# An expert stage whose rows GpSimd fetches and scatters tile by tile, by a table of slots that TensorE builds

### Which function is being tuned?

```
logits = x2 @ gate_w + gate_b              # 16 experts
top 2 experts, share = softmax of their two logits
y = sum over the two: share * (relu(x2 @ w1[e] + b1[e]) @ w2[e] + b2[e])
out = layer_norm(x2 + y) * gamma + beta (+ a residual kept earlier)
```

### What does the change do?

`finish` also stores `xn`, once normalized, to `x2_rows` in DRAM in node order (5 plain DMAs of 640 KB on SP, behind the loads of `w2`; SP waits for them at its end). `pass_one` writes no zeros to the rows of the expert tiles any more: 17 transfers less.

`experts` starts with a table. For slot (tile, partition) it holds the code `2 * node + choice + 1`, and 0 in an empty slot. VectorE splits each of the 50 columns of `place` in partition (`place & 127`) and tile (`place >> 7`), makes one-hot matrices of both (a group of 5 columns: 5x66, 5x128, and 5x66 multiplied by the code), and TensorE multiplies them, 50 matmuls of 128x128 by 128x66 that add up in one PSUM bank. Two tables of indices come from it: `come` (the node whose row a slot fetches; 0 where empty) and `go` (the row `2 * node + choice` of `back_rows` to which it is scattered; one of 4x128 spare rows where empty).

In the loop GpSimd fetches each tile's rows from `x2_rows` by `come` and scatters each result by `go`; rows and results have rings of 4 (before 3 and 2). SP loads `w1` and `b2` alone, and ScalarE stores nothing. After the loop `back_rows` is in node order, and SP loads it with 5 plain DMAs (2 KB to a node, 1.3 MB each) instead of 50 gathers.

```diff
@@ pass_one, sync
-            zeros = [... for n, count in (("typed2", TT), ("sent", NT)) for lo in range(0, count, 4)]
+            zeros = [... for n, count in (("typed2", TT),) for lo in range(0, count, 4)]
@@ finish, sync, behind the loads of w2
+            for g in range(NB // G5):
+                sp.wait_ge(s_x2, (g + 1) * G5)
+                sp.dma_start(x2_d[g * G5 * P:(g + 1) * G5 * P, :].rearrange("(b p) d -> p b d", p=P), xn[:, group(g), :]).then_inc(s_x2st, 16)
             sp.wait_ge(s_w2, 16 * EXPERTS)
+            sp.wait_ge(s_x2st, 16 * (NB // G5))
@@ experts, sync
-                if t == 0:
-                    sp.wait_ge(s_sent, 16 * TOP * NB)
-                wait(sp, s_turned, t - SENT + 1)
-                sp.dma_start(row[i], sent_d[t * P:(t + 1) * P, :]).then_inc(s_row[i], 16)
...
+            for i in range(ROWS):
+                sp.wait_ge(s_store[i], 16 * len(range(i, NT, ROWS)))
+            for g in range(NB // G5):
+                rows = back_d[g * G5 * P * TOP:(g + 1) * G5 * P * TOP, :]
+                sp.dma_start(back[:, g * G5:(g + 1) * G5, :, :].rearrange("p b c d -> p b (c d)"),
+                             rows.rearrange("(b p c) d -> p b (c d)", p=P, c=TOP)).then_inc(s_back[g], 16)
@@ experts, gpsimd
-            for c in range(TOP):
-                for b in range(NB):
-                    pool.indirect_dma_start(out=sent_d, out_offset=...(place[:, c, b:b + 1]), in_=xn[:, b, :]).then_inc(s_sent, 16)
-            for i in range(2):
-                pool.wait_ge(s_store[i], 16 * (NT // 2))
-            for b in range(NB):
-                for c in range(TOP):
-                    pool.indirect_dma_start(out=back[c][:, b, :], in_=back_d, in_offset=...(place[:, c, b:b + 1])).then_inc(s_back[b // G5], 16)
+            def fetch(t):
+                i = t % ROWS
+                wait(pool, s_turned, t - ROWS + 1)
+                pool.indirect_dma_start(out=row[i], in_=x2_d, in_offset=...(come[:, t:t + 1])).then_inc(s_row[i], 16)
+            pool.wait_ge(s_table, 1)
+            for t in range(ROWS):
+                fetch(t)
+            for t in range(NT):
+                pool.wait_ge(s_ycopy, t + 1)
+                pool.indirect_dma_start(out=back_d, out_offset=...(go[:, t:t + 1]), in_=y[t % ROWS]).then_inc(s_store[t % ROWS], 16)
+                if t + ROWS < NT:
+                    fetch(t + ROWS)
@@ experts, scalar
-            relu(0)
             for t in range(NT):
-                if t + 1 < NT:
-                    relu(t + 1)
-                store(t)
+                relu(t)
@@ experts, vector, ahead of the loop
+            ... 8 small instructions on 128x50 and less: key, lo, hi, code
+            for k in range(FIVES):          # 10
+                u, q = k % 2, slice(k * G5, (k + 1) * G5)
+                wait(dve, s_slot, k - 1)
+                have = link.post(nc.vector.tensor_tensor(hi_hot[u], bc(iota[:, 0:NT], 1, G5), bc(hi[:, q], 2, NT), ALU.is_equal))
+                nc.vector.tensor_tensor(lo_hot[u], bc(iota[:, 0:P], 1, G5), bc(lo[:, q], 2, P), ALU.is_equal)
+                link.until(have)
+                nc.vector.tensor_tensor(hi_hot[u], hi_hot[u], bc(code[:, q], 2, NT), ALU.mult).then_inc(s_hots, 1)
+            ... 6 small ones on 128x66 (dump), then
+            dve.wait_ge(s_slot, FIVES)
+            ... 6 small ones on 128x66: slot <- psS, come, go; the last .then_inc(s_table, 1)
@@ experts, vector, take(t)
-                wait(dve, s_store[t % 2], 16 * (t // 2))
+                wait(dve, s_store[t % ROWS], 16 * (t // ROWS))
@@ experts, tensor, ahead of the loop
+            for k in range(FIVES):
+                pe.wait_ge(s_hots, k + 1)
+                for i in range(G5):
+                    mm = nc.tensor.matmul(psS[:, 0:NT], lo_hot[k % 2][:, i, :], hi_hot[k % 2][:, i, :], start=..., stop=...)
+                mm.then_inc(s_slot, 1)
```

More of the change, by code:

```diff
@@ L1362, in _ @@
             wa = a["L0_gnn_Wa"]
-            zeros = [(dr[n], lo, min(lo + 4, count)) for n, count in (("typed2", TT), ("sent", NT)) for lo in range(0, count, 4)]
+            zeros = [(dr[n], lo, min(lo + 4, count)) for n, count in (("typed2", TT),) for lo in range(0, count, 4)]
             def side_load(k):
@@ L1819, in finish @@
     WA, big, agg = kp["WA"], kp["big"], xn
-    part_d, f2_d, mix_d, typed_d, typed2_d, typed_out_d = (dr[n] for n in ("part", "f2", "mix", "typed", "typed2", "typed_out2"))
+    part_d, f2_d, mix_d, typed_d, typed2_d, typed_out_d, x2_d = (dr[n] for n in ("part", "f2", "mix", "typed", "typed2", "typed_out2", "x2"))
     R2 = T2 * P
@@ L1913, in finish @@
         s_w2 = sem("s_w2")
+        s_x2st = sem("s_x2st")
         s_dve = sem("s_dve")
@@ L2312, in experts @@
         b2row = [room(D) for _ in range(SENT)]
-        row = [room(D) for _ in range(SENT)]
+        row = [room(D) for _ in range(ROWS)]
         rowT = [room(2, P) for _ in range(2)]
         hT = [room(FC, P) for _ in range(2)]
-        y = [room(D) for _ in range(2)]
+        y = [room(D) for _ in range(ROWS)]
         gamma, beta = room(D), room(D)
@@ L2321, in experts @@
         b1 = sb("b1", [EXPERTS, FF])
+        early = carver(second.rearrange("p b d -> p (b d)"))
+        lo, hi, code = (early(TOP * NB) for _ in range(3))
+        lo_hot = [early(G5, P) for _ in range(2)]
+        hi_hot = [early(G5, NT) for _ in range(2)]
+        slot, none, dump = (early(NT) for _ in range(3))
+        key = sb("key", [P, 2, TOP * NB], I32)
+        come = sb("come", [P, NT], I32)
+        go = sb("go", [P, NT], I32)
         psT = [ps(f"psT4{i}", [P, 4, P])[:, 0:2, :] for i in range(2)]
@@ L2331, in experts @@
         s_b1T = sem("s_b1T")
-        s_sent = sem("s_sent")
-        s_row = [sem(f"s_row{i}") for i in range(SENT)]
+        s_hots = sem("s_hots")
+        s_slot = sem("s_slot")
+        s_table = sem("s_table")
+        s_row = [sem(f"s_row{i}") for i in range(ROWS)]
         s_w1 = [sem(f"s_w1{i}") for i in range(SENT)]
@@ L2341, in experts @@
         s_ycopy = sem("s_ycopy")
-        s_store = [sem(f"s_store{i}") for i in range(2)]
+        s_store = [sem(f"s_store{i}") for i in range(ROWS)]
         s_back = [sem(f"s_back{g}") for g in range(NB // G5)]
@@ new lines, in _ @@
+            for c in range(TOP):
+                have = link.post(nc.vector.tensor_scalar(code[:, c * NB:(c + 1) * NB], iota[:, 0:NB], 2.0 * P, slot[:, 0:1], ALU.mult, ALU.add))
+            link.until(have)
+            link(nc.vector.tensor_scalar(code[:, NB:TOP * NB], code[:, NB:TOP * NB], 1.0, None, ALU.add))
+            for k in range(FIVES):
[3 more added lines that the diff above has]
+                nc.vector.tensor_tensor(lo_hot[u], bc(iota[:, 0:P], 1, G5), bc(lo[:, q], 2, P), ALU.is_equal)
+                link.until(have)
+                nc.vector.tensor_tensor(hi_hot[u], hi_hot[u], bc(code[:, q], 2, NT), ALU.mult).then_inc(s_hots, 1)
@@ new lines, in _ @@
+            link(nc.vector.tensor_scalar(dump, iota[:, 0:NT], 0.25, -0.375, ALU.mult, ALU.add))
+            link(nc.vector.tensor_scalar(none, dump, MAGIC, None, ALU.add))
+            link(nc.vector.tensor_scalar(none, none, -MAGIC, -4.0, ALU.add, ALU.mult))
+            link(nc.vector.tensor_tensor(dump, iota[:, 0:NT], none, ALU.add))
+            link(nc.vector.tensor_scalar(dump, dump, float(P), pidx[:, :], ALU.mult, ALU.add))
+            link(nc.vector.tensor_scalar(dump, dump, 2.0 * NP + 1, None, ALU.add))
@@ new lines, in _ @@
+            dve.wait_ge(s_slot, FIVES)
+            link(nc.vector.tensor_copy(slot, psS[:, 0:NT]))
+            link(nc.vector.tensor_scalar(come[:, :], slot, -1.0, 0.0, ALU.add, ALU.max))
+            link(nc.vector.tensor_scalar(come[:, :], come[:, :], 1, None, ALU.arith_shift_right))
+            link(nc.vector.tensor_scalar(none, slot, 0.5, None, ALU.is_lt))
+            link(nc.vector.tensor_tensor(none, none, dump, ALU.mult))
+            nc.vector.scalar_tensor_tensor(go[:, :], slot, -1.0, none, ALU.add, ALU.add).then_inc(s_table, 1)
@@ L2513, in _ @@
             mm.then_inc(s_bT, 1)
+            for k in range(FIVES):
+                pe.wait_ge(s_hots, k + 1)
+                for i in range(G5):
+                    mm = nc.tensor.matmul(psS[:, 0:NT], lo_hot[k % 2][:, i, :], hi_hot[k % 2][:, i, :], start=k + i == 0, stop=k == FIVES - 1 and i == G5 - 1)
+                mm.then_inc(s_slot, 1)
             turn_rows(0)
```

39 lines of the change are left out of this document (22 added, 17 removed).

### Where does the old version spend its time?

How to read it: one execution, slowest core, us unless ns; L and a number is a source line. 1 busy time by engine, 2 the same in 40 slices (tenths; PEclk the granted TensorE clock), 3 DMA queues, 4 the chain that set the end, 5 groups by cost and what they waited for, 6 DMA issues and landing times. The chain is left out here.

```text
span 6360.8 us, 66194 instructions
## 1 busy us (share of the span) xinstructions
PE 3684.9 (58%) x19029; PEld 2554.7 (40%) x19142; DVE 3579.2 (56%) x7715; ACT 2046.8 (32%) x4450; POOL 3327.8 (52%) x3099
## 2 busy tenths in 40 slices
PE   6634555555557555555545555555553999574583
PEld 5512232323234333333333333333332888443472
DVE  8753444444503576767767666666664777534114
ACT  6512222222101244444444444444442122012121
POOL 0276666666220376667667676666764665222103
PEclk5555565655566566666666666666666999755896
DMA  5235565654200376656556565655565898343563
GB/s 133 87 106 152 158 181 155 180 154 136 90 1 11 111 192 178 179 159 181 168 171 178 170 173 173 174 162 161 166 159 144 291 320 299 96 143 121 158 191 118
DMA packets 605535, 998.86 MB, mean 157 GB/s; under 512 B 148303, under 2 KB 404774, under 8 KB 605163
## 3 DMA queue, kind: packets, MB, share of 16 engines
q0 software_dynamic: 150288, 407.68, 21.8%
q1 hardware_dynamic: 348691, 330.50, 19.9%
q10 hardware_dynamic: 106200, 256.45, 11.9%
HBM read 606.68 MB, written 387.61 MB: 156 GB/s over the span
## 5 line engine op out<-in xcount | busy, mean ns | idle before, releaser
L1420 POOL DMA_INDIRECT kv_a<-kvq_rows,rec_a x904 | 968.0, 1071 | 675.9 <-DMA rec_a<-records 338.9
L636 POOL DMA_INDIRECT records<-stage,pos x806 | 890.6, 1105 | 742.9 <-DVE stage L874 508.1
L1428 POOL DMA_INDIRECT messages<-stg_a,rec_a x904 | 923.3, 1021 | 513.7 <-issue 263.2
L1576 PE MATMUL psA_a<-pay_a,oh_a 128*128 128x260 f32 (+1 forms) x1808 | 817.0, 628 | 0.6 <-ACT wout_a L1449 0.6
L1569 PE MATMUL small_a<-ident,top_a 5*128 5x5 f32 x226 | 57.3, 254 | 1277.4 <-DVE top_a L1547 845.1
L1576 PEld LDWEIGHTS psA_a<-pay_a,oh_a 128*128 128x128 f32 x1808 | 539.2, 312 | 130.7 <-issue 1.3
L1569 PEld LDWEIGHTS small_a<-ident,top_a 5*128 5x128 f32 x226 | 37.6, 166 | 1320.9 <-DVE top_a L1547 869.1
L860 DVE TENSOR_TENSOR pick<-psO,oh 128x357 f32<-128x357 f32 x248 | 113.1, 498 | 729.7 <-remote 522.0
L681 ACT ACTIVATE rings<-psE 128x512 bf16<-128x512 f32 x496 | 232.9, 516 | 897.5 <-remote 708.8
L1546 DVE TENSOR_TENSOR_SCAN fwd_a<-flag_a,small_a 4x128 f32<-4x128 f32 x226 | 91.1, 403 | 740.6 <-DMA low<-in_L_gnn_bq_dram 671.7
L1792 PE MATMUL psA_b<-msg_b,oh_b 128*128 128x260 f32 x1808 | 452.5, 395 | 1.0 <-DVE msg_b L1747 0.9
(11 more groups left out here) (472 smaller groups left out, 8998.4 us busy)
## 6 DMA issues: line engine op xcount, KB each, us to landing
messages<-zimg ACTq DMA_DIRECT2D x56, 2080.0 KB
msg_b<-messages ACTq DMA_DIRECT2D x56, 2080.0 KB
win_a<-kvq_rows SPq DMA_DIRECT2D x226, 236.0 KB
WA<-in_L_ffn_w_dram SPq DMA_DIRECT2D x66, 512.0 KB
part_rows<-wout_a SPq DMA_DIRECT2D x226, 132.5 KB
rings<-lo_keys SPq DMA_DIRECT2D x124, 208.0 KB
line_a<-flag_rows SPq DMA_DIRECT2D x226, 64.0 KB
kv_a<-kvq_rows,rec_a POOLq DMA_INDIRECT x904
```

Source lines behind the costliest of these rows:

```text
L636: pool.indirect_dma_start(out=rec_d, out_offset=bass.IndirectOffsetOnAxis(ap=pos1[:, t:t + 1], axis=0), in_=stage[:, t, :], in_offset=None ...
L1420: pool.indirect_dma_start(out=kv[u][:, j, :], out_offset=None, in_=kvq_d, in_offset=bass.IndirectOffsetOnAxis(ap=at[:, j, 4:5], axis=0)).t ...
L1428: pool.indirect_dma_start(out=msg_d, out_offset=bass.IndirectOffsetOnAxis(ap=at[:, j, 5:6], axis=0), in_=stg[t % 4][:, j, :], in_offset=No ...
L1576: mm = nc.tensor.matmul(psA[:, 0:n], oh[t % 2][:, :], pay[t % 2][:, j, 0:n], start=j == 0, stop=j == W - 1)
```

### What were the times without the change?

| what | us |
|---|---|
| median of 3 runs | 6364.68 |
| the profiled execution: its time | 6362.57 |
| its span | 6360.8 |
| busy over the span: TensorE, VectorE, GpSimd, ScalarE | 3684.9, 3579.2, 3327.8, 2046.8 |
| end of `finish`, last VectorE instruction | 5857.4 |
| `experts`: sending, until TensorE's first transpose | 5857.4 to 5926.1 |
| `experts`: the loop | 5926.1 to 6258.4 |
| `experts`: sum, norm and output | 6258.4 to 6360.8 |

### Did it help?

Run time went down by 1.4%.

The kernel after took a median of 6269.45 us (6260.75 to 6275.32, four runs); the kernel before took 6357.48 in the runs beside it. The ratio is 0.986, 95% interval 0.9837 to 0.9884: faster by 1.4%. The forecast was 6268, its range 6238 to 6308.

The account below looks back on a forecast made before the run. No engine was near full; bounds were GpSimd's issue in sending, TensorE in the loop, mostly GpSimd's gathers at the end. Gains 45.1 + 18.1 + 31.0 = 94.2 off 6362.6 gave 6268 us, range 6238 to 6308.

Parts of the forecast that it names:

- Front: From the last instruction of `finish` to the first layer: table replaces 50 scatters, first layer at 5888.5 instead of 5933.6, gain 45.1.
- the middle between the two clock levels: Table ready at 5883.6: ten groups last 23.3 us at TensorE's lower clock, 20.5 at the upper.
- Loop: From first layer to TensorE's end: row waits vanish, 63 periods at 4.65 us fall from 311.1 to 293.0, gain 18.1.
- the lead of 7.5 us: In the loop: time left for a fetch to land, from its issue until TensorE turns that tile.
- The bounds for a landing: In the loop: a gather takes 2.8 us from issue to use in light queues, 6.4 beside `w2` loads.
- first rival: In the loop: fetches land late from crowding with `w1`, the 18.1 us are lost, 6286 us; chance 0.12.
- The rival in which fetch and scatter pass GpSimd's queue one after the other: In the loop: transfers land in turn, 6813 us with landings of 6.4 us, 6337 with 2.8; chance 0.05.
- the 46 us: In the loop: GpSimd's gather, 0.7 us slower than SP's load, over 66 tiles; not charged, as the lead covers it.
- End: From TensorE's end to the span's end: plain loads replace 50 gathers, VectorE bounds, 102.4 us become 71.4, gain 31.0.
- one stop of VectorE: At the end: VectorE standing still under DMA traffic with nothing waited for, charged once at 6.2 us, bounds 0 and 12.4.
- L + 2.9: At the end: when the last scatter releases SP's loads, 2.9 us after the end of TensorE's last record.
- its scatter is issued at once and releases SP 2.4 us later: At the end: the last result's scatter goes out without delay once the result is taken, and SP's loads follow 2.4 us later.

Follow-up runs that it names:

- the ring of three: Kernel after with three row buffers instead of four, each fetch issued one tile later: ratio to before 1.0027, loop 426.3 us, stretches together 531.3.
- SP's early loads: Kernel before with four row buffers and SP's load of tile t+1's rows ahead of tile t's `w1`: ratio 0.9963, loop 309.7 us.

### Why was the prediction right, step by step?

**Front, 45.1 predicted, 42.7 measured.** I put the table at 24.9 us after VectorE's start in it, the middle between the two clock levels; it took 27.3 (5862.01 to 5889.26). TensorE needed 21.6 for its 100 records, which is the lower level (ten take 2.16, from the earlier trace rows I had 2.1). That it stayed there was open when I wrote; all eight kernels with this order of operands show 0.50 all through the table. The other part is a wait that I overlooked: `b1` is in use 3.6 us after SP's issue, and its transposes stand ahead of the table on TensorE, whose first record starts at 5866.10, though VectorE had its operands ready at 5865.1: 1.0 us. From the table to the first layer it was 4.96, predicted 4.9.

**Loop, 18.1 and 17.9.** The period of 4.65 was right, the lead of 7.5 us nearly (7.1), and the lead decides, as the ring of three shows from one side and SP's early loads from the other. The bounds for a landing, 2.8 and 6.4, were right as bounds: it is 3.8 to 5.9 in a loop whose DMA share is 0.46. How much lies behind the edge was not in the prediction, whose first rival took late fetches to cost the 18.1 alone: one ring buffer less and the gain of the whole change is gone, 531.3 against 503.4. The rival in which fetch and scatter pass GpSimd's queue one after the other did not come about.

Whether GpSimd's slower path had to be paid is settled by two rows of the stage table: 309.7 with SP's plain loads and 306.9 with GpSimd's gathers. The Trainium skill, "DMA: Bandwidth & Descriptors", section "Issuing engine by pattern", is right that the plain load lands sooner (2.1 against 2.9 us in quiet queues), but the 46 us that I had worked out for a fetch on the path were covered by the lead.

**End, 31.0 and 30.1: two errors that cancel.** I charged 6.2 us for one stop of VectorE with nothing waited for, and there was none: five groups, 50.1 us, unbroken. Against that I had SP's loads issued at L + 2.9, and they went out 6.6 us later, and landed in 6.2 us instead of 5.6. The step that failed is "its scatter is issued at once and releases SP 2.4 us later". I had asked whether VectorE's 6.8 us instruction holds SP's loads, and had not asked it of the scatter ahead of them, though the earlier trace rows showed it holding a gather. Without the cancelling I would have been 6 us off, still inside the range.

The stop itself I had laid to DMA traffic, and the traces speak against that. Two windows, the first over the stop of the earlier trace rows in the kernel before, the second over VectorE's work in the kernel after (columns as above):
```profile
6315.50:6321.70 6.20, 0.00 (x0) 0.00 (x0) 0.04 (x1) 0.30 (x1) 4.68 (x6) 0.50 0.35 105
```
```profile
6217.00:6230.00 13.00, 0.00 (x0) 0.00 (x0) 12.39 (x39) 2.87 (x6) 0.00 (x0) 0.50 1.00 373
```
At a DMA share of 1.00 VectorE didn't stop; at 0.35 it did, while GpSimd issued gathers. The three kernels with the 50 gathers all have such stops, the longest of them 6.2, 3.0 and 6.9 us, and the nine with plain loads have none. So the plain loads seem to have removed the stops too, and I charged for one. What a gather does to VectorE, or to ScalarE, whose result VectorE's next instruction needed at the end of that stop, isn't shown.

The rule for the held scatter was at hand. By the Trainium skill's "SBUF — State Buffer", section "SBUF: two separate sides", VectorE and GpSimd share one pair of ports, which one of them has for a whole instruction; VectorE needs it in a 2-port mode or, against a GpSimd instruction that reads SBUF, with two SBUF inputs, and a DMA is held where GpSimd writes its descriptors. The traces agree in the times, though none shows a port: 7.29 us for the scatter beside VectorE's instruction with two inputs, 0.96 without it, and single weightings of 3132 instead of 476 ns beside GpSimd's two instructions.

**Nothing for the zeros, the `x2` stores and ScalarE's stores.** For the zeros an experiment shows nothing beyond the spread of `pass_one`, and for ScalarE's stores the loop of 306.6 with them. The `x2` stores end inside `finish`, which ended 3.3 us later than before, against a spread of tens; no run tells their cost apart.

### What carries over to other kernels?

When a fetch is late in a loop, compare its time from issue to use with how far ahead it is issued, before changing how it is fetched: here an earlier issue alone gave 15 of 18 us, and one buffer less cost 119. Whatever GpSimd does, its DMA issues too, has to be laid beside VectorE's long instructions (here 7.29 us instead of 0.96 for one scatter): split or move the long one when a transfer on the path is issued in its shadow. And when a sum is right, look at its terms: 6.2 too much and 6.6 too little came out as nearly nothing.

### What did the runs show of the hardware that I had not expected?

- TensorE worked 21.6 us without a gap on 66 columns against 128x128 weights, and the granted clock stayed at 0.50 all the time; with the operands changed round it was 1.00 some 6 us into the same table (5800.06 to 5806).
- In the ring of three, 26 of 33 waits for rows, of 1.3 to 3.3 us, were followed by a first layer of 2.7 to 3.7 us instead of 2.02; all in all the waits cost about 1.6 times their own length (119 us for 73).
- A gather took 2.9 us from issue to use in quiet queues and 3.8 to 5.9 in the loop of the ring of three, though the DMA engines were busy less than half of the time (0.46).
- GpSimd and VectorE held each other off for whole instructions, in both directions: a scatter of 7.29 us instead of 0.96 beside a VectorE instruction of 6.81, and a weighting of 3132 ns instead of 476 beside a GpSimd instruction of 2.9 us.
- VectorE's stops of 3 to 7 us at the end came with GpSimd's 50 gathers, at a DMA share of 0.35, and not with plain loads at 1.00.
